# Expert gates and the causal mask move to VectorE in an eight-layer kernel on eight cores

## Chip, cores and metric

One Trainium2 chip, all 8 cores. Each core runs the same program on 4 of the 32 sequences (256 tokens of 128 features each) and does not talk to the others. The metric is device microseconds of the slowest core.

## What is computed

The reference is a stack of eight residual layers. Two of them matter here. The first layer is a causal attention with 16 heads of width 8 and a tanh cap on the scores:

```
scores = einsum('bqhd,bkhd->bhqk', q, k) / sqrt(8)
scores = tanh(scores / 50.0) * 50.0
scores = where(tril, scores, -inf)
y = einsum('bhqk,bkhd->bqhd', softmax(scores), v) @ w_o
```

The layers 6 and 8 (called g1 and g2 in the kernel) attend from head to head inside one token and then mix eight dense experts, all of them used for every token:

```
gate = softmax(h2 @ Wg + bg)                 # 8 gates per token
combined = einsum('btd,edf,bte->btf', h2, We, gate)
x = x + combined
```

The others are a LoRA mixture (twice), an uncausal attention, a gated delta rule (d and s in the kernel) and a gated linear recurrence (h).

## The kernel before

**Lanes.** The four sequences of a core are four lanes. Each lane has its own buffers (`bands`, `arena`, `x`, `x1`, `VX`, `small`) and two banks of PSUM, `BANK` and `BANK + 1`. A lane's program is a generator for each engine that yields between steps; the tables `ORDER` say, engine by engine, of which lane the next step is taken. So every engine's program is one fixed sequence of instructions in which four lanes are interleaved, and an instruction that waits for a semaphore holds up all that stands behind it on its engine. PE is TensorE, ACT is ScalarE, DVE is VectorE, POOL is GpSimd, and SP issues the DMAs.

**The causal attention (a).** PE makes the scores of one head, keys on the partitions (L451, `pe_attend`). ACT takes the tanh (L494), and after four heads one exp over all four (L501, `act_attend`). POOL then multiplies the blocks on the diagonal by a triangle of zeros and ones, two heads at a time (L638): 128x512 elements, 8 times a lane. PE multiplies by the values and sums the denominators, four heads at a time (L478), once both pairs are masked. The buffer `PR` holds eight heads, so ACT's tanh of head n waits for PE's product of head n - 8.

**The layers g1 and g2 (`g_layer`).** Behind the norms, PE makes queries, keys and values (L1130, L1139). DVE multiplies them element by element to products of 128x2048, twice for the scores (L1107) and twice with the softmaxed scores for the values (L1117, and L1279 adds the two halves); PE sums these products by matmuls with the identity (L1147 and L1157). Then come the output projection (L1162), a norm (L342 is its matmul), the gate logits (L1167) and a softmax of 16 numbers per token on DVE (L1292 to L1300). The experts follow in four rounds, two for each tile of 128 tokens:

- PE multiplies one token tile by the weights of four experts, 128x512 into `BANK + 1` (L1177). The next round uses the same bank, so it waits until this one has been read.
- ACT scales the four experts' results by their gates, one 128x128 instruction each, from PSUM to `gated` in `bands` (L1220).
- PE adds the four scaled results into the token tile by four matmuls with the identity (L1193); in g2 another such matmul first adds x (L1188). The four of round r are issued behind the expert matmul of round r + 1.

There are 2 layers x 4 lanes x 4 rounds = 32 rounds. A float32 matmul shows as two records in the profile. DVE adds the result to x (L1305), and behind g2 ACT copies it out (L1402) and SP stores it.

```
e.wait_ge(*after(L + "experts", r + 1))
for n in range(4):
    ins = e.activation(gated[:, r, n, :], ps[:, BANK + 1, n * P:(n + 1) * P], ACT.Identity, bias=ZERO, scale=small[:, 3, expert:expert + 1])
ins.then_inc(sem(L + "gated"), 1)
```

**Function tables.** ACT loads another table whenever its next function is not in the one it holds (L237); tanh and exp of the attention share one, ln and exp of the norms another.

## Time and profile before

| | us |
|---|---|
| median of 3 runs (600.3 to 602.42) | 602.36 |
| the profiled execution's own time | 600.93 |
| its span on the slowest core (core 4) | 599.2 |
| spans of all cores | 590.9 to 599.2 |
| TensorE busy | 500.2 (83%) |
| VectorE busy | 358.1 (60%) |
| ScalarE busy | 329.5 (55%) |
| GpSimd busy | 120.3 (20%) |

The span runs from the first to the last instruction on a core; 1.7 us of the execution lie around it. Busy times are unions, so two overlapping instructions of one engine count once. The shares are averages over eight layers with different limits, and are read stage by stage below.

### The profile page before, as it was taken

Reading aid. Unit: us, or ns where it says so; the run is one execution under the profiler, and the core shown is the slowest. Engines: PE = TensorE matmul, PEld = TensorE weight load, DVE = VectorE, ACT = ScalarE, POOL = GpSimd, SP = SyncE. Lnnn points to the kernel's source line nnn. Section 1 sums busy time; section 2 is a strip of 40 time slices with the busy share of each in tenths; the row PEclk is TensorE's granted clock in tenths of the full one; section 3 lists DMA queues with packets and bytes.
Section 4 is the critical chain, followed back from the end, with each engine's and each line's share of the span. In section 5 each row is a group of like instructions: output and inputs, shape, how many; then the busy total and the mean of one; then the engine's idle time right before and its main releaser. Section 6 shows DMA issues by size and latency. Waiting matters only on the chain.

```text
span 599.2 us, 15590 instructions; the slowest of 8 cores (590.9 to 599.2 us)
## 1 busy us (share of the span) xinstructions
PE 500.2 (83%) x6776; PEld 338.8 (57%) x6776; DVE 358.1 (60%) x861; ACT 329.5 (55%) x690; POOL 120.3 (20%) x96
## 2 busy tenths in 40 slices
PE   6757777985797998977866697999999899899895
PEld 3422344661453443555645575877777677687673
DVE  4690000489795757476526547579667588699630
ACT  3457999750457575742150022216778987834564
POOL 9924767111136542300000000000000000000000
PEclk9755899896699998985589676999999999989999
DMA  7465000044503001112101100000000000000000
GB/s 183 150 146 119 2 2 1 2 103 117 98 3 94 16 5 19 21 23 39 21 4 22 21 4 3 1 3 2 1 0 2 0 1 2 0 2 9 1 10 18
DMA packets 33872, 18.99 MB, mean 32 GB/s; under 512 B 19148, under 2 KB 32652, under 8 KB 32972
## 3 DMA queue, kind: packets, MB, share of 16 engines
q1 hardware_dynamic: 33804, 18.00, 13.5%
q8 instruction: 53, 0.87, 0.6%
q14 instruction: 15, 0.12, 0.1%
HBM read 11.18 MB, written 6.72 MB: 30 GB/s over the span
## 4 chain that ended last, share of the span: by engine, by line
PE 50%; ACT 15%; DVE 15%; DMA 11%; issue 6%; SPq 2%; POOL 1%; ACTq 0%; DVEq 0%
PE ps L1147 10%; PE ps L899 6%; PE ps L1157 4%; PE ps L1177 4%; DMA bands<-q_out 4%; PE ps L478 4%; ACT arena L494 3%; DVE arena L793 3%; PE ps L1193 3%; ACT bands L1220 3%; DVE bands L1107 2%; PE ps L451 2%; ACT arena L501 2%; PE ps L342 2%; DMA row_sb<-rows_dram 2%
## 5 line engine op out<-in xcount | busy, mean ns | idle before, releaser
L1147 PE MATMUL ps<-bands,const_sb 128*128 128x256 f32 x256 | 65.9, 411 | 5.4 <-DVE bands L1107 5.2
L451 PE MATMUL ps<-bands 128*128 128x256 bf16 (+1 forms) x256 | 47.1, 284 | 18.5 <-ACT arena L494 9.3
L1220 ACT ACTIVATE bands<-ps,eps,small 128x128 f32<-128x128 f32 x128 | 47.8, 456 | 26.6 <-PE ps L1177 15.4
L1147 PEld LDWEIGHTS ps<-bands,const_sb 128*128 128x128 f32 x256 | 51.4, 206 | 16.1 <-DVE bands L1107 7.9
L503 ACT ACTIVATE arena<-ps,eps 128x512 f32<-128x512 f32 x64 | 42.7, 684 | 24.6 <-PE ps L451 24.4
L815 POOL TENSOR_TENSOR arena<-arena 128x512 f32<-128x512 f32 x32 | 40.7, 1290 | 72.5 <-PE ps L478 41.7
L899 PE MATMUL ps<-arena,bands 32*32 32x16 f32 (+1 forms) x1984 | 32.8, 200 | 24.6 <-issue 14.6
L899 PEld LDWEIGHTS ps<-arena,bands 32*32 32x32 f32 x1984 | 26.1, 118 | 39.4 <-issue 23.5
L638 POOL TENSOR_TENSOR arena<-arena,const_sb 128x512 f32<-128x512 f32 x32 | 39.8, 1270 | 28.1 <-ACT arena L501 28.1
L793 DVE TENSOR_REDUCE arena<-ps 128x2 f32<-128x512 f32 x64 | 40.9, 685 | 6.8 <-PE ps L746 6.5
L451 PEld LDWEIGHTS ps<-bands 128*128 128x128 bf16 x256 | 17.7, 101 | 48.3 <-ACT arena L494 18.4
L1107 DVE TENSOR_TENSOR bands<-arena,ps 128x2048 f32<-128x2048 f32 x16 | 35.9, 2282 | 8.6 <-PE ps L1139 8.6
L377 DVE TENSOR_TENSOR arena<-ps,arena 128x256 f32<-128x256 f32 x20 | 8.3, 420 | 51.1 <-ACT arena L356 51.1
L1177 PE MATMUL ps<-w_sb,arena 128*128 128x512 f32 x64 | 33.6, 609 | 5.2 <-ACT bands L1220 5.0
L1117 DVE TENSOR_TENSOR bands<-VX,ps 128x2048 f32<-128x2048 f32 x16 | 36.5, 2281 | 0.1
L478 PE MATMUL ps<-arena,VX 128*32 128x256 f32 (+1 forms) x512 | 34.9, 376 | 0.3 <-POOL arena L638 0.3
L342 PE MATMUL ps<-arena,const_sb 128*128 128x256 f32 x88 | 30.7, 440 | 5.2 <-ACT arena L348 3.6
L746 PE MATMUL ps<-bands 128*128 128x256 bf16 x128 | 26.5, 313 | 8.7 <-DMA bands<-q_out 4.9
L1157 PE MATMUL ps<-const_sb,bands 128*128 128x128 f32 x256 | 32.8, 277 | 0.1
L1157 PEld LDWEIGHTS ps<-const_sb,bands 128*128 128x128 f32 x256 | 31.1, 192 | 1.3 <-DVE bands L1279 0.4
L494 ACT ACTIVATE arena<-ps 128x384 f32<-128x384 f32 x64 | 27.5, 526 | 4.1 <-PE ps L451 4.0
L339 PE MATMUL ps<-x,const_sb 128*128 128x256 f32 x64 | 23.5, 463 | 3.9 <-DVE x L1095 2.0
(268 smaller groups left out, 1008.8 us busy)
## 6 DMA issues: line engine op xcount, KB each, us to landing
bands<-q_out SPq DMA_DIRECT2D x8, 384.0 KB, 5.4
w_sb<-weights_dram SPq DMA_DIRECT2D x1, 2284.0 KB, 17.7
q_out<-arena SPq DMA_DIRECT2D x8, 192.0 KB, 2.4
bands<-k_out SPq DMA_DIRECT2D x4, 384.0 KB, 5.4
const_sb<-consts_dram SPq DMA_DIRECT2D x1, 1360.0 KB, 10.2
q_out<-arena SPq DMA_DIRECT2D x8, 128.0 KB, 2.2
k_out<-arena SPq DMA_DIRECT2D x4, 192.0 KB, 2.3
x<-x_dram_in SPq DMA_DIRECT2D x4, 128.0 KB, 3.9
```

What stands on the lines that cost most here:

```text
L342: pe.matmul(half(3), K("mean"), sq, start=True, stop=True).then_inc(sem(ph + "variance"), 1)
L451: ins = pe.matmul(ps[:, BANK, t * SEQ:(t + 1) * SEQ - lo], KX[:, hk, t * P:(t + 1) * P], QX[:, h, lo:SEQ], start=True, stop=True)
L478: ins = pe.matmul(ps[STRIP * g:STRIP * (g + 1), BANK + 1, (where - 2) * SEQ + lo:(where - 1) * SEQ], lhs, rhs, start=(i == 0 and t == 0 an ...
L494: act.activation(PR[:, n % RING, 0:width], scores, ACT.Tanh, scale=scale / CAP).then_inc(sem(L + "capped"), 1)
L503: act.activation(PR[:, n % RING, 0:width], scores, ACT.Exp, scale=scale, bias=ZERO)\
L793: e.tensor_reduce(neg_max[:, :, n], ps[:, BANK + n % 2, :].rearrange("p (t k) -> p t k", t=TT), AX_X, ALU.max, negate=True).then_inc(sem(" ...
L899: ins = pe.matmul(out[two], lhs[two], rhs[two], skip_group_check=True, **flags)
L1107: return eng_.tensor_tensor(products[t].rearrange("p (d h g) -> p d h g", h=HEADS, g=HEADS), q_tok[:, t].rearrange("p h d -> p d h").unsqu ...
L1147: ins = e.matmul(half(t), K("ident"), products[t][:, d * SEQ:(d + 1) * SEQ], start=(k == 0 and d == 0), stop=(d == HD - 1), skip_group_che ...
L1157: ins = e.matmul(half(1)[:, t * P:(t + 1) * P], products[t][:, n * P:(n + 1) * P], K("ident"), start=(t == 0 and n == 0), stop=(n == sums ...
L1177: e.matmul(ps[:, BANK + 1, :], xn[:, t * P:(t + 1) * P], W("g_e", quad * 4 * P, (quad + 1) * 4 * P), start=True, stop=True)\
L1220: ins = e.activation(gated[:, r, n, :], ps[:, BANK + 1, n * P:(n + 1) * P], ACT.Identity, bias=ZERO, scale=small[:, 3, expert:expert + 1])
```

## The change

ACT no longer takes part in the expert rounds. DVE does all four rounds of a lane: one multiplication of 128x512 from PSUM by the gates, broadcast over the 128 columns of each expert, and after every second round one addition of the two rounds of a token tile in place. PE therefore mixes only four blocks a token tile in place of eight. DVE also applies the causal mask, four heads in one instruction of 128x1024, 4 times a lane; POOL had done it 8 times a lane. The tables are new for all five engines.

```diff
+GATED_ON_DVE = (0, 1, 2, 3)
 ORDER = dict(
-    pe=("01010123230011232200110313222330300001010100000012012030000001230120111000001112123123100001111122222300"
+    pe=("01010123230011232200110313223233000001010100000012031200000001230120110111100002123010110101112300122212"
...
-    pool_pairs=[("a_masked", HEADS // 2), ("b_summed", HEADS // 2)],
-    dve_heads=[("b_row_max", HEADS)],
+    pool_pairs=[("b_summed", HEADS // 2)],
+    dve_heads=[("a_masked", QUADS), ("b_row_max", HEADS)],
...
-                    pe.wait_ge(*after(L + ("masked" if causal else "summed"), 2 * m))
+                    if causal:
+                        pe.wait_ge(*after(L + "masked", m))
+                    else:
+                        pe.wait_ge(*after(L + "summed", 2 * m))
...
+                    tri = K("causal")[:, 0:P].unsqueeze(1).unsqueeze(1).broadcast_to([P, 4, TT, P])
+                    for quad in range(QUADS):
+                        yield 25 + 4 * quad + 4
+                        e.wait_ge(*after("a_exp", 4 * (quad + 1) // EXP_HEADS))
+                        n = 4 * quad % RING
+                        v = PR[:, n:n + 4, :].rearrange("p j (t k) -> p j t k", t=TT)[:, :, :, 0:P]
+                        e.tensor_tensor(v, v, tri, ALU.mult).then_inc(sem("a_masked"), 1)
...
+                def wait_gated(r):
+                    on_dve = sum(i <= r for i in GATED_ON_DVE)
+                    if r in GATED_ON_DVE:
+                        e.wait_ge(*after(L + "scaled", on_dve))
...
-                        if r:
-                            yield 40 + 1.5 * r
+                        if r and r % 2 == 0:
+                            yield 41.3 + 1.5 * r
+                            t = r // 2 - 1
+                            e.wait_ge(*after(L + "joined", t + 1))
...
                             for n in range(4):
-                                block, other = gated[:, r - 1, n, :], K("ident")
+                                block, other = gated[:, 2 * t, n, :], K("ident")
...
                     for r in range(2 * TT):
+                        if r in GATED_ON_DVE:
+                            continue
                         yield 41 + 1.5 * r
...
+                    for r in range(2 * TT):
+                        k = sum(i < r for i in GATED_ON_DVE)
+                        if r in GATED_ON_DVE:
+                            yield 41 + 1.5 * r
+                            if k == 0:
+                                e.wait_ge(*after(L + "gate"))
+                            e.wait_ge(*after(L + "experts", r + 1))
+                            e.tensor_tensor(gated[:, r, :, :], ps[:, BANK + 1, :].rearrange("p (e f) -> p e f", e=4),
+                                            small[:, 3, 4 * r:4 * r + 4].unsqueeze(2).broadcast_to([P, 4, P]), ALU.mult).then_inc(sem(L + "scaled"), 1)
+                        if r % 2:
+                            yield 41.9 + 1.5 * r
+                            wait_gated(r - 1)
+                            wait_gated(r)
+                            e.tensor_tensor(gated[:, r - 1, :, :], gated[:, r - 1, :, :], gated[:, r, :, :], ALU.add).then_inc(sem(L + "joined"), 1)
```

In the changed kernel the expert matmul is L1189, the identity matmuls L1199 and L1204, the scaling L1321, the addition L1327 and the mask L633; L1107, L1117 and L1279 of before are L1112, L1122 and L1292 there.

How the instructions now stand, at three places. First PE, the end of its program, the rounds of lane 3 in g2; the rows of before, from the first expert matmul of that lane on:

```order
L1177 MATMUL ps<-w_sb,arena 128x512 [waits lane3_dve_result]
L1177 MATMUL ps<-w_sb,arena 128x512 [waits lane3_act_gated]
L1188 MATMUL ps<-const_sb,x 128x128 [waits lane3_dve_result]
L1193 MATMUL ps<-bands,const_sb 128x128 x4
L1177 MATMUL ps<-w_sb,arena 128x512 [waits lane3_act_gated]
L1193 MATMUL ps<-bands,const_sb 128x128 x4
L1177 MATMUL ps<-w_sb,arena 128x512 [waits lane3_act_gated]
L1188 MATMUL ps<-const_sb,x 128x128
L1193 MATMUL ps<-bands,const_sb 128x128 x4
L1193 MATMUL ps<-bands,const_sb 128x128 [waits lane3_act_gated]
L1193 MATMUL ps<-bands,const_sb 128x128 x3
```

and of the change:

```order
L1189 MATMUL ps<-w_sb,arena 128x512 [waits lane3_dve_result]
L1189 MATMUL ps<-w_sb,arena 128x512 [waits lane3_dve_gated] x2
L1199 MATMUL ps<-const_sb,x 128x128 [waits lane3_dve_result,lane3_dve_joined]
L1204 MATMUL ps<-bands,const_sb 128x128 x4
L1189 MATMUL ps<-w_sb,arena 128x512 [waits lane3_dve_gated]
L1199 MATMUL ps<-const_sb,x 128x128 [waits lane3_dve_joined]
L1204 MATMUL ps<-bands,const_sb 128x128 x4
```

Sixteen mixing matmuls became eight, and the first four now stand between the expert matmuls of rounds 2 and 3.

Second DVE in g2, between the normalisation of lane 3's softmaxed scores and its first halving of the value products. Before:

```order
L1270 RECIPROCAL small<-small 128x32 [waits lane3_dve_chain]
L1271 TENSOR_TENSOR VX<-VX,small 128x512 [waits lane3_dve_chain]
L1292 TENSOR_TENSOR small<-ps,row_sb 128x16 [waits lane2_pe_result]
L1117 TENSOR_TENSOR bands<-VX,ps 128x2048 [waits lane3_dve_chain]
L1294 TENSOR_REDUCE stat<-small 128x2 [waits lane2_dve_chain]
L1279 TENSOR_TENSOR bands<-bands 128x1024 [waits lane3_dve_chain]
```

and of the change:

```order
L1283 RECIPROCAL small<-small 128x32 [waits lane3_dve_chain,lane2_dve_result]
L1284 TENSOR_TENSOR VX<-VX,small 128x512 [waits lane3_dve_chain]
L1321 TENSOR_TENSOR bands<-ps,small 128x512 [waits lane1_pe_experts]
L1122 TENSOR_TENSOR bands<-VX,ps 128x2048 [waits lane3_dve_chain]
L1327 TENSOR_TENSOR bands<-bands 128x512 [waits lane1_dve_gated]
L383 SCALAR_TENSOR_TENSOR arena<-x_2,col_sb,arena 128x256 [waits lane2_act_result]
L1300 TENSOR_TENSOR x<-x,x_2 128x256
L1321 TENSOR_TENSOR bands<-ps,small 128x512 [waits lane1_pe_experts]
L1292 TENSOR_TENSOR bands<-bands 128x1024 [waits lane3_dve_chain]
```

Two scalings and an addition of lane 1's rounds stand there now. Between lane 3's pair of score products and its last halving, the program of the change has 8 scalings and 4 additions of the lanes 0 and 1; before there was none, since ACT had them.

Third DVE in the causal attention. Before, its program went from the last preparations of lane 3 straight to the end of lane 0's attention:

```order
L605 COPY VX<-ps 128x8x8 x3
L516 TENSOR_TENSOR arena<-ps,arena 128x256 [waits lane0_act_result]
L623 TENSOR_TENSOR x<-x,ps 128x256 [waits lane0_pe_result]
```

and in the change eight masks come first:

```order
L612 COPY VX<-ps 128x8x8 x3
L633 TENSOR_TENSOR arena<-arena,const_sb 128x8x128 [waits lane0_act_exp] x2
L633 TENSOR_TENSOR arena<-arena,const_sb 128x8x128 [waits lane1_act_exp]
L633 TENSOR_TENSOR arena<-arena,const_sb 128x8x128 [waits lane0_act_exp]
L633 TENSOR_TENSOR arena<-arena,const_sb 128x8x128 [waits lane2_act_exp]
L633 TENSOR_TENSOR arena<-arena,const_sb 128x8x128 [waits lane1_act_exp]
L633 TENSOR_TENSOR arena<-arena,const_sb 128x8x128 [waits lane0_act_exp]
L633 TENSOR_TENSOR arena<-arena,const_sb 128x8x128 [waits lane1_act_exp]
L523 TENSOR_TENSOR arena<-ps,arena 128x256 [waits lane0_act_result]
```

The masks left POOL's program, and the other eight follow among DVE's steps of the next layer. ACT's new sequence switches tables more often: 17 table loads in all where there were 15, both of the added ones in this attention.

## Rows read from the trace of the kernel before

**Rows 1.** The page, busy time of each engine over the span.
```profile
PE 500.2 (83%) x6776; PEld 338.8 (57%) x6776; DVE 358.1 (60%) x861; ACT 329.5 (55%) x690; POOL 120.3 (20%) x96
```

**Rows 2.** Windows: stretch in us, then busy us (count) of each engine, clock, DMA.
```profile
core 4: us, PE busy (x) PEld busy (x) DVE busy (x) ACT busy (x) POOL busy (x), PEclk, DMA share, GB/s
547.40:573.00 25.60, 22.24 (x128) 17.96 (x127) 19.48 (x32) 10.36 (x27) 0.00 (x0) 1.00 0.01 3
48.00:101.00 53.00, 41.91 (x562) 21.21 (x566) 0.84 (x2) 50.08 (x80) 35.91 (x29) 0.88 0.12 26
380.00:580.00 200.00, 190.18 (x1488) 151.45 (x1488) 147.59 (x249) 126.40 (x282) 0.00 (x0) 0.99 0.01 2
```

**Rows 3.** Waits of PE between 380 and 580 us, the three largest.
```profile
PE ps L1147 <- DVE bands L1107: 5.2, 4, 1.9
PE ps L1177 <- ACT bands L1220: 1.9, 2, 1.2
PE ps L342 <- ACT arena L348: 0.9, 1, 0.9
```

**Rows 4.** Groups of PE by line and shape, 380 to 580 us: busy us, mean ns.
```profile
L1193 PE MATMUL ps<-const_sb,bands 128*128 128x128 f32 x128 | 17.0, 275 | 0.0
...
L1193 PE MATMUL ps<-bands,const_sb 128*128 128x128 f32 x80 | 10.6, 275 | 0.0
```

**Rows 5.** Timeline, lane 3's rounds at the end: start us, us, engine line.
```profile
584.45 1.02 PE L1177 MATMUL ps<-w_sb,arena 128*128 128x512 f32 x2
584.52 0.17 DVE L1299 RECIPROCAL stat<-stat 128x2 f32<-128x2 f32 x1
...
585.57 1.50 ACT L1220 ACTIVATE bands<-ps,eps,small 128x128 f32<-128x128 f32 x4 [0.54 <-PE ps L1177]
587.13 0.30 PEld L1177 LDWEIGHTS ps<-w_sb,arena 128*128 128x128 f32 x2 [2.48 <-ACT bands L1220]
587.13 1.13 PE L1177 MATMUL ps<-w_sb,arena 128*128 128x512 f32 x2 [1.66 <-ACT bands L1220]
...
588.29 1.50 ACT L1220 ACTIVATE bands<-ps,eps,small 128x128 f32<-128x128 f32 x4 [1.22 <-PE ps L1177]
588.31 1.06 PE L1193 MATMUL ps<-bands,const_sb 128*128 128x128 f32 x8
...
595.29 1.16 PE L1193 MATMUL ps<-bands,const_sb 128*128 128x128 f32 x8 [0.48 <-ACT bands L1220]
```

**Rows 6.** Groups by line and shape: the new instructions' nearest rows, and what they replace.
```profile
L969 DVE TENSOR_TENSOR bands<-turn_ident,ps 128x512 f32<-128x512 f32 x4 | 2.7, 681 | 0.8 <-PE ps L899 0.8
L944 DVE TENSOR_TENSOR arena<-arena 128x512 f32<-128x512 f32 x4 | 2.8, 690 | 0.1
L1279 DVE TENSOR_TENSOR bands<-bands 128x1024 f32<-128x1024 f32 x16 | 19.5, 1220 | 0.1
L1117 DVE TENSOR_TENSOR bands<-VX,ps 128x2048 f32<-128x2048 f32 x16 | 36.5, 2281 | 0.1
L1220 ACT ACTIVATE bands<-ps,eps,small 128x128 f32<-128x128 f32 x128 | 47.8, 456 | 26.6 <-PE ps L1177 15.4 <-DVE small L1300 11.2
L638 POOL TENSOR_TENSOR arena<-arena,const_sb 128x512 f32<-128x512 f32 x32 | 39.8, 1270 | 28.1 <-ACT arena L501 28.1
L237 ACT ACT_TABLE_LOAD x15 | 19.2, 1283 | 2.8 <-PE ps L342 1.8 <-PEq L1600 0.7
```

**Rows 7.** The chain of waits between 84 and 98 us: start us, us, what.
```profile
86.32 1.58 ACT arena L501
87.91 0.07 issue
87.97 7.45 POOL arena L638 x6
95.42 0.04 issue
95.47 1.51 PE ps L478 x32
```

**Rows 8.** Windows of 4 and 20 us, columns as in Rows 2.
```profile
520.00:524.00 4.00, 2.06 (x8) 1.12 (x7) 3.71 (x4) 3.90 (x8) 0.00 (x0) 1.00 0.00 0
524.00:528.00 4.00, 4.00 (x12) 3.24 (x12) 4.00 (x7) 0.54 (x1) 0.00 (x0) 0.59 0.00 0
...
400.00:420.00 20.00, 20.00 (x277) 15.99 (x276) 18.40 (x34) 9.80 (x26) 0.00 (x0) 1.00 0.01 2
520.00:540.00 20.00, 18.05 (x90) 14.61 (x89) 18.82 (x26) 9.54 (x21) 0.00 (x0) 0.91 0.01 1
```

75 lines of the change are left out of this document (34 added, 41 removed).

## The prediction

> **What bounds the kernel now.** I read the busy shares first, then windows of 20 us over the span, then, for the stretches that the change touches, the waits, the groups by line and the timeline.
>
> Over the whole span TensorE (PE) is the fullest engine, with 500.2 of 599.2 us, but VectorE (DVE) at 358.1 and ScalarE (ACT) at 329.5 are not far behind [rows 1], so the answer has to come from the stages. The reader should see three of them.
>
> The expert layers g1 and g2 fill 380 to 580 us. PE is busy for 190.18 of these 200 us, DVE for 147.59, ACT for 126.40 [rows 2], and PE's largest wait in them is 5.2 us for DVE's score products; for ACT's scalings it waits only 1.9 us [rows 3]. This stretch is bound by the work of PE, and by the order in which four lanes hand it over.
>
> The end, from 584 us on, is lane 3's four expert rounds alone. They follow each other every 2.72 us on average (584.45 to 587.13 is the first step): expert matmul, ACT's four scalings of 1.50 us, next expert matmul, and PE sits idle for part of each [rows 5]. This is bound by latency.
>
> The causal attention, 48 to 101 us, has ACT busy for 50.08 of 53 us, POOL for 35.91, and DVE for 0.84 [rows 2]. ACT bounds it; once the chain of waits goes for 7.45 us through six masks in a row on POOL [rows 7].
>
> **The change, part by part.**
>
> *Mixing matmuls.* PE loses half of its identity matmuls. Those of 380 to 580 us cost 17.0 + 10.6 = 27.6 us of busy time [rows 4]; half of it is 13.8 us. PE is the bound there, so I count it in full: -13.8.
>
> *The last rounds.* A round of the change is the expert matmul, then one DVE multiplication of 128x512 out of PSUM. The nearest row has the same shape and source, 0.681 us [rows 6]. With 1.16 us from the start of the matmul to the start of the scaling, and 0.06 us back to PE, both read from [rows 5] (587.13 to 588.29, and 587.07 to 587.13), a round takes 1.16 + 0.68 + 0.06 = 1.90 us in place of 2.72. I lay it out from the same start, scaling at 585.57: it ends at 586.25, the next two at 588.15 and 590.05; the first token tile's matmuls (1.44 us, with the one that adds x) now stand between the expert matmuls of rounds 2 and 3 and push the last one to about 590.75, so its scaling ends at 592.6. The addition of two rounds (0.69 us by the nearest row [rows 6]) and the last four matmuls (1.16) end at 594.5, where before they ended at 596.45 [rows 5]: -2.0. The addition is a link that was not there, and it eats a third of what the shorter rounds give.
>
> Of ScalarE against VectorE for this job the Trainium skill has a rule that speaks against this term, in its page VectorE: DVE Perf Modes, in the section on the TRN2 errata: a read from PSUM costs VectorE 120 cycles at 0.96 GHz plus one for each element, ScalarE 172 at 1.2 GHz. That is 0.658 us for the one DVE multiplication, and 0.25 us for each of ACT's four. The trace agrees for DVE (0.681) and not for ACT, whose four take 1.50 us together and 0.456 each; by the page's figure a round would be shortened by 0.3 us only and the sum would come out some 1.5 us smaller. The trace decides.
>
> *DVE's new work in g1 and g2.* 28 of the 32 scalings (all but lane 3's last four) x 0.681 = 19.1 us and 14 of the 16 additions x 0.690 = 9.7 us fall ahead of the end [rows 6]. DVE goes from 147.59 to 176.4 us; PE from 190.18 to 176.4 as well. In the 186.2 us that would be left of this stretch, both would have to be 95% busy, each waiting for the other. What this costs no row shows directly. It is bounded by the fullest slices of before: where DVE had 18.40 of 20 us, PE had all of its 20; where DVE had 18.82, PE had 18.05, that is 90% [rows 8]. With the first ratio nothing is lost; with the second PE's 176.4 us take 195.5, a loss of 9.3. And one place is named in the code: between lane 3's score products and its last halving in g2, DVE's program now holds 8 scalings and 4 additions of other lanes, 8 x 0.68 + 4 x 0.69 = 8.2 us, where DVE had 25.60 - 19.48 = 6.1 us of idle time [rows 2]; so at least 2.1 us come onto the path. I take +5, the middle, since the slice at 90% is of this very stage and the other of one in which lanes are not at the same step. Ends: 0 and +9.3.
>
> *The mask.* 16 DVE masks of 128x1024 at 1.22 us by the nearest row replace 32 of 1.27 us on POOL [rows 6]. They lie in a stretch where DVE is empty [rows 2], so they take nothing from DVE's other work. ACT sets the pace there, so most of the shorter masks is hidden; on the path I count the one place in the chain, 7.45 us that become 3 x 1.22 = 3.7 [rows 7]: -3.8, with 0 and -7.5 as ends. Against it ACT's new order has two more table loads of 1.283 us in the engine that bounds this stage [rows 6]: +2.6. Net -1.2. If DVE were not empty, each mask would hold up PE's four-head product; it is.
>
> *ACT without scalings*, 47.8 us less [rows 6], is worth nothing by itself: its cover is PE, which barely waited for it. POOL is now empty until the second attention, nothing waits behind it. No DMA is added or moved past another.
>
> *The new tables* also move steps of the stages that nothing else touches. I cost that at 0, with 6 us either way as ends: a few waits of the size of [rows 3].
>
> **Sum**, against the profiled execution: 600.93 - 13.8 - 2.0 - 1.2 + 5 = 588.9 us. That execution lies 1.4 us below the median of the three runs shown (602.36); from the median it would be 590.4. I forecast 589.6.
>
> **Rivals.**
>
> *PE's freed time comes back as waits.* DVE at 95% in a fixed order is as good as a bound. Crowding then costs its upper end and lane 3 pays part of the 8.2 us again: 588.9 - 5 + 9.3 + 4 = 597. For it: PE waited for DVE more than for anyone [rows 3]. Against it: slices with DVE at 92% and PE at 100% exist [rows 8]. Range 593 to 602.
>
> *Everything fits.* The crowding costs nothing, and the laid-out order also takes waits out of other stages: 588.9 - 5 - 6 = 578. For it: ACT's freed time lets a lane's norms and softmax run at once, and the lanes' attention phases start further apart. Against it: two engines at 95% each.
>
> *Slower: rounds stuck behind DVE's long products.* A scaling that stands behind a 128x2048 product comes up to 2.28 us late [rows 6], and PE, in fixed order, stands at the next expert matmul because both share one bank. ACT had nothing of that length there. With 28 rounds ahead of the last four, the gain of 17.0 us (13.8 + 2.0 + 1.2) is gone when PE loses 0.61 us in each, and at 1 us in each the time is 600.93 - 17.0 + 28 = 612; I put the rival at 608. It gets worse where PE's clock falls: after a slice with PE busy 2.06 of 4 us the next 4 us were granted 0.59 of the clock, near the lower level of 1.2 GHz [rows 8]. Against it: other lanes' steps stand between the rounds of a lane in many places, and PE waited only 1.9 us for these scalings before.
>
> *The change does not do what it says* I rule out: the order shows the scalings gone from ACT and 64 mixing matmuls gone from PE.
>
> **How the numbers follow.** Forecast 589.6, with 584 to 594 as its own range: 0.54. PE's time comes back as waits: 0.20. Everything fits: 0.15. Slower: 0.11. The range of 577 to 601 holds the first three but for the far end of the lowest (0.05) and of the second (0.03), and leaves out the last. A measurement of this kernel can tell about 0.5%, 3 us, from no change, so faster means under 599.3. That takes the forecast, the case where everything fits and 0.12 of the second case: 0.81. Within 0.5% lies most of what is left of the second and a little of the last: 0.09. Slower: 0.10.
>
> **What would show it.** In the changed profile the identity matmuls should cost some 17 us in all and no longer 34, and the last rounds should follow each other every 1.9 us with a scaling of 0.68. Between g1's first rounds and the end, PE and DVE should both be about 95% busy, with PE's waits for DVE at about 10 to 15 us in sum. In the causal attention POOL should be idle and ACT as full as before. I am wrong if PE's busy time falls by 17 us and the span by under 6: then the waits have moved to DVE's scalings or products, and the waits of PE name them. I am wrong on the other side if the span falls by over 22: then other stages got shorter, which the windows of 120 to 380 us would show.

## The result: slower by 1.4%

The changed kernel takes 609.96 us, median of four runs (608.82 to 611.01), beside 602.04 for the kernel before in the same comparison. The ratio is 1.0137, with a 95% interval of 1.0108 to 1.0166. The forecast was 589.6 us with a range of 577 to 601, so the result lies outside it and on the other side.

### The profile after

The page, busy time of each engine over the span of 607.0 us (core 5, the slowest):

```profile
PE 494.1 (81%) x6648; PEld 328.3 (54%) x6648; DVE 407.1 (67%) x925; ACT 288.7 (48%) x564; POOL 80.5 (13%) x64
```

Beside [rows 1] the work went where the change sends it: DVE has 49.0 us more, ACT 40.8 less, POOL 39.8 less. PE has only 6.1 us less, though its mixing fell by more, as the groups by line and shape over the whole span show (partitions x elements, count | busy us, mean ns | idle before and its releaser):

```profile
L1321 DVE TENSOR_TENSOR bands<-ps,small 128x512 f32<-128x512 f32 x32 | 21.9, 686 | 9.2 <-PE ps L1189 9.0
L1327 DVE TENSOR_TENSOR bands<-bands 128x512 f32<-128x512 f32 x16 | 11.0, 688 | 0.8
L633 DVE TENSOR_TENSOR arena<-arena,const_sb 128x1024 f32<-128x1024 f32 x16 | 19.6, 1224 | 36.1 <-ACT arena L508 36.1
L241 ACT ACT_TABLE_LOAD x17 | 21.8, 1283 | 1.0 <-PEq L1627 0.7
L1204 PE MATMUL ps<-const_sb,bands 128*128 128x128 f32 x64 | 8.6, 278 | 1.0 <-DVE bands L1327 1.0
L1204 PE MATMUL ps<-bands,const_sb 128*128 128x128 f32 x64 | 9.3, 293 | 0.0
```

Every new instruction costs what the nearest row had said: 686 ns for the scaling (681), 688 for the addition (690), 1224 for the mask (1220) [rows 6]. What a piece costs by itself was never the difficulty of this case.

The windows, as in [rows 2] and [rows 8] (stretch, then busy us and count of PE, its weight loads, DVE, ACT, POOL, then the granted clock):

```profile
48.00:101.00 53.00, 41.26 (x478) 21.22 (x478) 19.27 (x30) 49.36 (x80) 0.00 (x0) 0.84 0.14 27
380.00:580.00 200.00, 180.35 (x1155) 137.20 (x1154) 174.51 (x288) 90.47 (x175) 0.00 (x0) 0.98 0.01 2
520.00:540.00 20.00, 16.24 (x81) 12.76 (x82) 18.88 (x19) 4.18 (x9) 0.00 (x0) 0.91 0.00 1
540.00:560.00 20.00, 18.73 (x101) 15.16 (x100) 19.56 (x28) 3.94 (x9) 0.00 (x0) 1.00 0.00 1
560.00:580.00 20.00, 16.54 (x82) 12.19 (x81) 18.58 (x34) 3.16 (x8) 0.00 (x0) 0.84 0.02 7
...
547.60:579.50 31.90, 28.23 (x142) 21.05 (x141) 30.07 (x56) 5.70 (x13) 0.00 (x0) 0.91 0.02 5
```

Between 520 and 580 us DVE is busy for 57.0 of 60 us and PE for 51.5. The last row is the stretch from the end of lane 3's last score product of g2 to the end of its last value product. The same stretch of the kernel before is this row:

```profile
551.90:571.70 19.80, 17.81 (x99) 13.95 (x98) 13.68 (x27) 9.97 (x26) 0.00 (x0) 1.00 0.00 1
```

It took 19.8 us with 13.68 of them on DVE, and now takes 31.9 with 30.07. DVE has 16.4 us more to do in it, and only 6.1 us of idle time to do it in, of which it still leaves 1.8. But less than half of the 16.4 us is scalings and additions, as DVE's groups of the two stretches show, before first:

```profile
L1117 DVE TENSOR_TENSOR bands<-VX,ps 128x2048 f32<-128x2048 f32 x2 | 4.6, 2284 | 0.0
```

```profile
L1122 DVE TENSOR_TENSOR bands<-VX,ps 128x2048 f32<-128x2048 f32 x4 | 9.1, 2279 | 0.0
L1321 DVE TENSOR_TENSOR bands<-ps,small 128x512 f32<-128x512 f32 x8 | 5.5, 682 | 0.0
L1327 DVE TENSOR_TENSOR bands<-bands 128x512 f32<-128x512 f32 x3 | 2.1, 687 | 0.0
```

Seven scalings (the eighth begins as the stretch ends) and three additions are 6.8 us. Most of the rest is lane 2: both of its value products and its softmax now stand behind lane 3's score products, where the tables of before had the value products ahead of them. So the two stretches do not hold the same work, and the milestone "last score product" comes early in the changed kernel partly because lane 2's products were put behind it.

The waits of PE from 380 to 580 us, beside [rows 3] (us in total, times, longest):

```profile
PE ps L1159 <- DVE bands L1112: 5.5, 4, 2.3
PE ps L1151 <- DVE arena L1252: 3.2, 2, 1.7
PE ps L1199 <- DVE bands L1327: 2.2, 2, 1.7
PE ps L346 <- ACT arena L355: 1.9, 2, 1.5
PE ps L1189 <- DVE bands L1321: 1.4, 3, 0.7
```

The largest wait is the old one. What is new is spread over small ones: projections for which DVE prepares (L1252), additions (L1327), scalings (L1321).

Where the time went is read from lane 3's milestones on DVE, taken from the timelines of both kernels, in us from the start of the span:

| lane 3 | before | after | difference |
|---|---|---|---|
| r layer's last step (x) | 419.1 | 413.2 | -5.9 |
| g1's last step (x) | 496.7 | 486.6 | -10.1 |
| h's last step (x) | 535.3 | 530.5 | -4.8 |
| g2, last score product ends | 551.9 | 547.6 | -4.3 |
| g2, last value product ends | 571.7 | 579.5 | +7.8 |
| g2, gates ready | 584.9 | 595.3 | +10.4 |
| end of the span | 599.2 | 607.0 | +7.8 |

The changed kernel is 10 us ahead after g1 and loses all of it and more between there and lane 3's gates, most of it in lane 3's g2: 33.0 us from its last score product to its gates have become 47.7. Behind the gates it wins 2.6 us back. The last rounds in the timeline (start, us, engine and line), to be laid beside [rows 5]:

```profile
594.37 1.12 PE L1189 MATMUL ps<-w_sb,arena 128*128 128x512 f32 x2 [0.68 <-DVE small L1308]
...
595.61 0.69 DVE L1321 TENSOR_TENSOR bands<-ps,small 128x512 f32<-128x512 f32 x1 [0.33 <-PE ps L1189]
...
597.52 0.69 DVE L1321 TENSOR_TENSOR bands<-ps,small 128x512 f32<-128x512 f32 x1 [1.22 <-PE ps L1189]
...
602.19 0.69 DVE L1327 TENSOR_TENSOR bands<-bands 128x512 f32<-128x512 f32 x1
...
603.26 1.06 PE L1204 MATMUL ps<-bands,const_sb 128*128 128x128 f32 x8
```

A round takes 1.91 us (595.61 to 597.52).

### The profile page after: what moved, and what is told of

Its sections match the earlier page's. It is cut to its first block, busy times and chain, and to the rows that moved or that the text cites. A ratio compares the mean times of both kernels' runs of the same rounds, so it can differ in the third digit from the quotient of the medians.

```text
span 607.0 us, 15252 instructions; the slowest of 8 cores (600.2 to 607.0 us)
## 1 busy us (share of the span) xinstructions
PE 494.1 (81%) x6648; PEld 328.3 (54%) x6648; DVE 407.1 (67%) x925; ACT 288.7 (48%) x564; POOL 80.5 (13%) x64
## 4 chain that ended last, share of the span: by engine, by line
PE 40%; DVE 26%; ACT 15%; issue 10%; DMA 8%; SPq 1%; POOL 0%; DVEq 0%; ACTq 0%
PE ps L904 7%; PE ps L1159 6%; PE ps L485 3%; ACT arena L501 3%; DMA bands<-q_out 3%; DVE bands L1112 3%; PE ps L1169 3%; PE ps L1189 3%; PE ps L455 2%; ACT L241 2%; PE ps L343 2%; DVE arena L798 2%; PE ps L346 2%; ACT arena L508 2%; PE ps L1204 2%
## 5 line engine op out<-in xcount | busy, mean ns | idle before, releaser
L1159 PE MATMUL ps<-bands,const_sb 128*128 128x256 f32 x256 | 63.7, 396 | 5.5 <-DVE bands L1112 5.5
L455 PE MATMUL ps<-bands 128*128 128x256 bf16 (+1 forms) x256 | 46.9, 283 | 18.1 <-ACT arena L501 11.3
L1159 PEld LDWEIGHTS ps<-bands,const_sb 128*128 128x128 f32 x256 | 48.9, 197 | 13.5 <-DVE bands L1112 6.4
L904 PE MATMUL ps<-arena,bands 32*32 32x32 f32 (+1 forms) x1984 | 36.6, 210 | 11.9 <-issue 7.8
L904 PEld LDWEIGHTS ps<-arena,bands 32*32 32x32 f32 x1984 | 30.7, 134 | 25.7 <-issue 18.2
L455 PEld LDWEIGHTS ps<-bands 128*128 128x128 bf16 x256 | 19.3, 103 | 45.9 <-ACT arena L501 19.7
L633 DVE TENSOR_TENSOR arena<-arena,const_sb 128x1024 f32<-128x1024 f32 x16 | 19.6, 1224 | 36.1 <-ACT arena L508 36.1
L904 PE MATMUL ps<-bands 32*32 32x32 f32 (+1 forms) x1504 | 31.6, 245 | 11.0 <-issue 11.0
L485 PE MATMUL ps<-arena,VX 128*32 128x256 f32 (+1 forms) x512 | 37.5, 391 | 2.5 <-DVE arena L633 2.5
L1189 PE MATMUL ps<-w_sb,arena 128*128 128x512 f32 x64 | 34.8, 626 | 3.8 <-DVE bands L1321 3.1
L1112 DVE TENSOR_TENSOR bands<-arena,ps 128x2048 f32<-128x2048 f32 x16 | 35.8, 2279 | 2.3 <-PE ps L1151 2.3
L1122 DVE TENSOR_TENSOR bands<-VX,ps 128x2048 f32<-128x2048 f32 x16 | 36.5, 2280 | 0.1
L904 PEld LDWEIGHTS ps<-bands 32*32 32x32 f32 x1504 | 27.1, 140 | 15.9 <-issue 15.8
L1321 DVE TENSOR_TENSOR bands<-ps,small 128x512 f32<-128x512 f32 x32 | 21.9, 686 | 9.2 <-PE ps L1189 9.0
## 6 DMA issues: line engine op xcount, KB each, us to landing
w_sb<-weights_dram SPq DMA_DIRECT2D x1, 2284.0 KB, 15.4
```

Source lines behind the costliest of these rows:

```text
L455: ins = pe.matmul(ps[:, BANK, t * SEQ:(t + 1) * SEQ - lo], KX[:, hk, t * P:(t + 1) * P], QX[:, h, lo:SEQ], start=True, stop=True)
L485: ins = pe.matmul(ps[STRIP * g:STRIP * (g + 1), BANK + 1, (where - 2) * SEQ + lo:(where - 1) * SEQ], lhs, rhs, start=(i == 0 and t == 0 an ...
L904: ins = pe.matmul(out[two], lhs[two], rhs[two], skip_group_check=True, **flags)
L1112: return eng_.tensor_tensor(products[t].rearrange("p (d h g) -> p d h g", h=HEADS, g=HEADS), q_tok[:, t].rearrange("p h d -> p d h").unsqu ...
L1159: ins = e.matmul(half(t), K("ident"), products[t][:, d * SEQ:(d + 1) * SEQ], start=(k == 0 and d == 0), stop=(d == HD - 1), skip_group_che ...
L1189: e.matmul(ps[:, BANK + 1, :], xn[:, t * P:(t + 1) * P], W("g_e", quad * 4 * P, (quad + 1) * 4 * P), start=True, stop=True)\
```

## The experiments

Each kernel was timed against the kernel before on the same chip. The ratio is to the kernel before; 0.01 of it is 6.0 us:

| | what it is | ratio, 95% interval |
|---|---|---|
| e1 | before, mask on DVE | 1.0001 (0.9984 to 1.0017) |
| e2 | the whole change, steps in the order of before | 1.0290 (1.0263 to 1.0317) |
| e3 | changed kernel, g2's gates back on ACT | 1.0250 (1.0229 to 1.0270) |
| e4 | changed kernel's order, all gates on ACT | 1.0505 (1.0486 to 1.0525) |
| e5 | e2, DVE's new instructions cut to 64 elements | 1.0056 (1.0032 to 1.0081) |
| e6 | changed kernel, cut in the same way | 1.0056 (1.0036 to 1.0076) |
| e7 | changed kernel, mixing matmuls cut to 16 columns | 1.0271 (1.0239 to 1.0303) |
| e8 | before, only lane 3's last rounds on DVE | 0.9970 (0.9951 to 0.9989) |
| e9 | before, mixing matmuls cut to 16 columns | 1.0151 (1.0121 to 1.0182) |
| e10 | changed kernel, each mixing matmul twice | 1.0336 (1.0307 to 1.0366) |
| e11 | e2 without the addition, PE mixes eight blocks | 1.0075 (1.0053 to 1.0097) |
| e12 | e8, expert products in two banks | 0.9925 (0.9899 to 0.9951) |
| e13 | before, half of the mixing left out | 1.0005 (0.9980 to 1.0030) |
| e14 | e2 without the addition, PE mixes four blocks | 1.0204 (1.0159 to 1.0250) |
| e15 | changed kernel without the addition | 1.0151 (1.0114 to 1.0189) |
| e16 | e12, lane 2's last rounds on DVE too | 0.9883 (0.9850 to 0.9916) |
| e17 | e14, each mixing matmul twice | 1.0342 (1.0309 to 1.0375) |
| e18 | e2, each mixing matmul twice | 1.0439 (1.0392 to 1.0486) |

The kernels cut or left short in e5, e6, e7 and e9 leave out part of the gated sum, e13, e14, e15 and e17 leave out half of it, and e10, e17 and e18 add what they mix twice.

The ratio mixes three parts of a core's time, which the profiled execution of each kernel gives on all eight cores: up to lane 3's last step of the r layer (mean of the cores, us), from there to lane 3's gates of g2 (lowest and highest of the cores), and from the gates to the end:

| | up to r's end | r's end to gates | gates to end |
|---|---|---|---|
| before | 415.5 | 165.8 to 165.9 | 14.2 to 14.3 |
| changed | 410.2 | 180.2 to 182.3 | 11.7 to 11.8, two cores 14.2 and 14.7 |
| e2 | 417.9 | 179.1 to 183.1 | 12.6 to 14.3 |
| e3 | 409.3 | 184.0 to 185.7 | 15.6 to 16.8 |
| e4 | 410.0 | 197.9 to 202.7 | 15.6 to 15.9 |
| e5 | 418.1 | 168.9 to 173.5 | 10.7 to 10.8 |
| e9 | 415.8 | 165.7, three cores 169.0 to 172.1 | 18.1 to 18.4 |
| e11 | 417.8 | 170.9, one core 172.6 | 10.8 to 10.9 |
| e13 | 417.0 | 163.9 to 164.0 | 14.7 to 14.8, two cores 15.7 and 18.1 |
| e14 | 418.7 | 175.8 to 181.9 | 11.7 to 11.8 |
| e17 | 418.0 | 180.4 to 187.6 | 14.3 to 14.5 |

The first part differs by up to 10 us between the cores of one execution. The second does not differ by more than 0.1 us in the kernel before and in e13, so it tells far smaller differences than the ratio does.

Two theories at the start: A, DVE's own time in g1 and g2 pushes the lanes' steps back; B, the new tables lose the time and the change itself gains.

"In the order of before" means that the steps that both kernels have keep the sequence of the kernel before on every engine, and the new DVE steps (and PE's mixing once a tile) stand in between where their inputs were estimated to be ready. What these runs cost holds for that one choice of places.

### e1: the mask alone

```diff
-pool_pairs=[("a_masked", HEADS // 2), ("b_summed", HEADS // 2)],
-dve_heads=[("b_row_max", HEADS)],
+pool_pairs=[("b_summed", HEADS // 2)],
+dve_heads=[("a_masked", QUADS), ("b_row_max", HEADS)],
```

> The mask alone on VectorE, with the order of the kernel before kept for every other step; gates on ScalarE. My prediction's term: -3.8 us in the chain, no added table load, so 598 to 602. Theory A (VectorE's work in g2 is what costs) and theory B (the new order costs) both want this at or just below the kernel before, 598 to 602. If the mask itself were the cause, it would be 605 or more.

601.61 us against 601.61, as both theories allow. The mask is worth nothing, and ACT fills that stage with or without it (48.72 of 53 us in e1, 50.08 before).

### e2 to e4: the change and the order, crossed

e2 puts the whole change under the order of before. e3 and e4 keep the order of the changed kernel and give gates back to ACT:

```diff
-GATED_ON_DVE = (0, 1, 2, 3)
+GATED_ON_DVE = {(layer, lane): rounds}   # e3: () in g2; e4: () in g1 and g2
```

> The whole change, but every step that both kernels share stands in the order of the kernel before, and only the new steps of VectorE are put in where their inputs are ready. Theory A (scalings and additions crowd VectorE while all lanes are in g2, so lane 3 waits): still slower than before, 606 to 618. Theory B (the new tables bring lane 0 thirty us late out of the delta rule and bunch the lanes): the old order keeps the lanes apart and the change pays, 588 to 598.

> The changed kernel and its order, but in g2 ScalarE scales again and TensorE mixes all eight blocks; g1 stays on VectorE. Theory A: the 16 scalings and 8 additions leave VectorE where it is fullest, lane 3 gets from its score products to its gates in about 35 us in place of 47.7, the last rounds take 2.6 us longer and TensorE has 8.5 us more: 596 to 602. Theory B: the order is what costs, and TensorE's 8.5 us come on top: 608 to 616.

> The order of the changed kernel with the mask on VectorE, but all gates of g1 and g2 on ScalarE. It is the tables alone with the mask. Theory A: the order is neutral or good by itself, and TensorE has the old 500 us again: 597 to 604. Theory B: 612 to 625, since TensorE's work is back and the bad order stays.

The results are 618.43, 617.04 and 632.29 us. Theory B falls with e2: without the new tables the change is slower still, by a little more than A had it. But A in its simple form fails too, in e3: DVE has 14 us less to do than in the changed kernel, and the time rises by 7. The four runs form a cross: ACT's gates cost nothing in the old order and 5% in the new one, DVE's gates cost 2.9% in the old order and 1.4% in the new. With DVE's gates the new tables give back half of what the gates cost; with ACT's they cost 5%.

The three parts say where. The new tables bring lane 3 to the end of its r layer 5 to 8 us earlier, whoever has the gates (409.3 to 410.2 us, beside 415.5 before and 417.9 in e2; in the two runs with cut instructions in this order, e6 and e7, it is 414), and in these runs that is the whole of their gain: from there to the gates the changed kernel needs as long as e2 (181.5 and 180.2 us in the mean). With ACT's gates they lose at least 32 us in that part (e4). And of e3's 7 us over the changed kernel, about 3 lie in that part and 3 to 4 behind the gates, where lane 3's last rounds are ACT's again.

Where e2 loses is seen against e1, whose sequence it shares: lane 3's r layer ends at 419.4 (e1: 420.2), its g1 at 505.0 (497.8), its last value product of g2 at 591.2 (572.8).

### e5 and e6: DVE's new instructions cut short

```diff
-e.tensor_tensor(gated[:, r, :, :], ps[:, BANK + 1, :].rearrange("p (e f) -> p e f", e=4),
+e.tensor_tensor(gated[:, r, :, 0:16], ps[:, BANK + 1, :].rearrange("p (e f) -> p e f", e=4)[:, :, 0:16],
```

(and the addition in the same way).

> The kernel of e2 (the change in the order of before, 618.4 us) with DVE's new scalings and additions cut to 16 of each block's 128 columns, with the same waits and the same places in the order; it leaves out that part of the gated sum. Theory A (the 31 us of DVE time itself push back lane 3's products and its other steps; e2 loses 9 us in g1 and 9 in g2 while it is 1.5 ahead before): with it gone the change shows the 13.8 us of PE, so 588 to 598 us. Theory B (the hand-overs that the order adds, PE to DVE for each round, make the loss, however short the instruction is): 610 to 618 us.

> The changed kernel (610.0 us) with the same cut of DVE's scalings and additions to 16 of 128 columns; leaves out that part of the gated sum. Theory A (DVE is what bounds the last stage, 93 to 98% busy from 520 to 580 us): 590 to 600 us. Theory C (the new tables set the time by their places, since giving the g2 gates back to ACT moved lane 3's products by nothing): 605 to 610 us.

In e5 the scalings fall to 221 ns and the additions to 219, 21 us of DVE's time in all (406.5 to 385.5). The ratio falls by 2.3%, 14 us: DVE's time is most of what e2 loses, as A has it. But A also expected the gain of PE's removed work to appear once DVE was out of the way, 588 to 598 us, and e5 is at 607.5. It is still slower than the kernel before, which has twice the mixing on PE. In the new order the same cut gives 0.8% (606.94 us), which is what theory C had, the places in the order. So a second question stood open: what is PE's removed work worth?

### e7, e9 and e10: PE's mixing made cheaper, and dearer

```diff
-ins = e.matmul(token_tile, block, other, start=(L == "g1_" and r == 1 and n == 0),
+ins = e.matmul(token_tile[:, 0:16], block, other[:, 0:16], start=(L == "g1_" and r == 1 and n == 0),
```

> The changed kernel with PE's 128 mixing matmuls cut to 16 of 128 columns each (from 17.9 us to an estimated 8 to 10, worked out from their 280 ns and the 195 ns of the 16-column ones of L904); leaves out most of the sum's columns. Theory A (DVE bounds the g stages, PE's freed time is worth nothing): within 2 us of the changed kernel, 608 to 611 us. Rival (PE is still what bounds them): 600 to 605 us.

> The kernel before (603 us in the last comparison) with nothing changed but its 256 mixing matmuls of L1193, each cut to 16 of 128 columns; leaves out most of the gated sum. PE's work falls by some 15 to 20 us (34.1 us at 275 ns, the short ones estimated at 120 to 160 ns each). The premise of the prediction (PE's busy time in 380 to 580 us sets the time, so work taken off it comes back): 585 to 593 us. Theory A2 (PE's work in the mixing lies beside waits that other engines set, or the clock falls when PE does less): 600 to 605 us.

620.21 and 609.85 us: e7 and e9 miss every case of their expectations, and do not test what they were made for. The cut matmuls are no shorter, as the groups of e9 show:

```profile
L1193 PE MATMUL ps<-bands,const_sb 128*128 128x16 f32 x128 | 20.8, 300 | 0.1
...
L1193 PE MATMUL ps<-const_sb,bands 128*128 128x16 f32 x128 | 15.5, 253 | 0.0
```

36.3 us for sixteen columns, and 34.1 (17.1 and 17.0) for 128 over the whole span of the kernel before: in this kernel the price of such a matmul is not in its columns. The first group is g2's and holds the stretches with a fallen clock; g1's, at a granted clock of 0.99 to 1.00, went only from 275 to 253 ns. Their weight loads (128x128) take 254 and 191 ns in the same view. e9 is slower because the granted clock fell in the last 40 us: 0.66 between 560 and 580 us and 0.77 between 580 and 600 on its slowest core, where the kernel before had 1.00 in both. Five of its cores reach the gates in the time of the kernel before (165.7 us), three take 169.0 to 172.1, and all eight need 4 us more behind the gates.

e10 goes the other way and issues each of the changed kernel's mixing matmuls twice.

> The changed kernel (610.0 us) with each of its 128 mixing matmuls issued twice in a row, 17.9 us more of PE work; the gated sum is doubled by it. If PE's work counts: 622 to 632 us. Theory A2 (cutting PE's work cost 8 us in e7 and the granted clock went from 0.875 to 0.857, so more work should raise the clock): 603 to 612 us.

621.10 us, next to the first case. PE's work counts in that direction: 14.9 us more of mixing (32.8 in place of 17.9) cost 2.0%, 12 us.

### e8: the last rounds alone

```diff
+GATED_ON_DVE = {..., ("g2_", 3): (0, 1, 2, 3)}   # all others ()
```

> The kernel before with nothing but lane 3's four rounds of g2 on DVE (scaled, added and mixed once a tile), in the order of before. The term of the last rounds alone: 2 us off and 1 us of PE work less, so 598 to 600.5 us. If the last rounds give nothing outside the changed order: 601 to 603 us.

The ratio says 1.8 us off, as forecast, and from the gates to the end all eight cores take 12.1 us in place of 14.2. The term of the last rounds is right, and needs nothing else of the change.

### e13: half of PE's mixing, and nothing else

```diff
 for n in range(4):
...
-    ins = e.matmul(token_tile, block, other, start=(L == "g1_" and r == 1 and n == 0),
-                   stop=(r % 2 == 0 and n == 3), skip_group_check=True)
+    if r % 2 == 0:
+        ins = e.matmul(token_tile, block, other, start=(L == "g1_" and r == 2 and n == 0), stop=(n == 3), skip_group_check=True)
```

> The kernel before with the mixing of each token tile's first round left out (128 of the 256 matmuls of L1193, 17 us of PE; those of the second round stay where they are), nothing added to DVE and the order unchanged; leaves out half of the gated sum. If PE's removed work comes back as the prediction has it (81%, 13.8 of 17): ratio 0.975 to 0.981. If the fixed order and the waits of the other engines keep it: 0.992 to 1.002. If the granted clock falls with it and costs more than it saves: above 1.002.

602.38 us, the second case. This is the run that decides the prediction's largest term. PE is relieved of as many mixing matmuls as in the change (128 records, 15.4 us of busy time: 18.7 are left of 34.1), DVE of nothing, and the time does not move. The windows of both kernels, each on its slowest core:

```profile
400.00:580.00 180.00, 170.36 (x1088) 135.25 (x1087) 134.12 (x226) 122.53 (x274) 0.00 (x0) 0.99 0.01 2
```

and of e13:

```profile
400.00:580.00 180.00, 162.25 (x990) 122.83 (x989) 135.24 (x226) 122.55 (x274) 0.00 (x0) 1.00 0.01 2
```

In the same 180 us DVE and ACT do the same work (134 and 135 us, 122.5 and 122.6), and so stand at the same place of their programs; PE is busy for 8.1 us less and idles for it. Its waits in this stretch:

```profile
PE ps L1147 <- DVE bands L1107: 6.1, 4, 1.9
PE ps L1177 <- ACT bands L1221: 2.9, 3, 1.2
PE ps L1157 <- DVE bands L1280: 1.7, 4, 0.5
PE ps L339 <- DVE x L1306: 1.5, 2, 1.0
PE ps L1332 <- DVE bands L1394: 1.1, 1, 1.1
```

The first two are each 1 us longer than in [rows 3], and the other three do not stand there: at places where PE used to arrive late it now arrives early and waits. From the end of lane 3's r layer to its gates e13 needs 163.9 us on every core, the kernel before 165.8. So 1.9 us of PE's freed time do come back, against the 13.8 forecast. Behind the gates six cores lose 0.5 us of it, and the core that sets the time loses more than all. Lane 3's rounds on core 0 in the timeline:

```profile
588.46 1.12 PE L1177 MATMUL ps<-w_sb,arena 128*128 128x512 f32 x2 [1.66 <-ACT bands L1221]
...
591.18 2.07 PE L1177 MATMUL ps<-w_sb,arena 128*128 128x512 f32 x2 [1.38 <-ACT bands L1221]
```

and its granted clock around the second (windows of 4 us):

```profile
588.00:592.00 4.00, 2.17 (x5) 1.18 (x6) 0.00 (x0) 1.91 (x6) 0.00 (x0) 0.80 0.00 0
592.00:596.00 4.00, 4.00 (x12) 2.59 (x11) 0.00 (x0) 1.51 (x4) 0.00 (x0) 0.50 0.00 0
```

The same matmul takes 1.12 us and, at 0.50 of the clock, the lower level of 1.2 GHz, 2.07. Ahead of it PE had been busy for 2.17 of 4 us, and the clock had been down once before (0.62 between 584 and 588 us). What tips it is not shown: core 1 was as little busy (2.62 and 1.95 us of 4 from 584 and from 588 us) and kept 1.00.

### e11, e14, e15: the addition taken apart

e11 lets DVE scale all rounds and PE mix eight blocks a tile at the places of before. e14 is e2 with this edit, e15 the changed kernel with it:

```diff
-e.wait_ge(*after(L + "joined", t + 1))
+wait_gated(2 * t)
+wait_gated(2 * t + 1)
...
-e.tensor_tensor(gated[:, r - 1, :, :], gated[:, r - 1, :, :], gated[:, r, :, :], ALU.add).then_inc(sem(L + "joined"), 1)
```

> The kernel of e2 (the change in the order of before, ratio 1.029) with DVE scaling all rounds but adding nothing, so that PE mixes eight blocks a tile as before: 11.0 us less of DVE, 17 more of PE, no wait for an addition. Theory A (DVE's time is what costs, PE's is worth little): the additions' share of e2's loss goes, ratio 1.012 to 1.020. If it is the scaling's hand-over that costs and the addition nothing: 1.025 to 1.035. If PE's time counts as predicted: above 1.035.

> The kernel of e2 (the change in the order of before, ratio 1.029) with DVE's additions left out and PE's half mixing waiting for the scaling of both rounds instead; leaves out half of the gated sum. Against e11 (1.0075) it has 17 us less of PE, against e2 it lacks 11.0 us of DVE and the wait for it. If the addition's DVE time and wait are what turn e11 into e2 and PE's work is worth its 13.8: 0.980 to 0.990. If PE's removed work is worth little here: 1.003 to 1.012. If it is the later start of the mixing that costs (it now waits for both rounds): 1.015 to 1.025.

> The changed kernel (ratio 1.0137) with DVE's additions left out in the same way; leaves out half of the gated sum. If the additions are the cost in the new order too: 0.995 to 1.004. If the new order is set by places and PE's work, as e3 and e10 suggest: 1.006 to 1.012.

Three steps lead from the kernel before to e2. All scalings on DVE: +0.75% (e11, below all that was expected of it), 22 us of DVE time for 4.5 us. Half the mixing off PE and moved behind both rounds of a tile: +1.3% more (e14), the third case, the later start of the mixing. The additions: +0.9% more (e2), 11.0 us of DVE time for 5 us. Work was taken off PE in the middle step, and the time rose by 8 us. The steps are no fixed prices: shortening the scalings and additions in e5 gave back 2.3%, more than the 0.75 and 0.9% that they cost here. Behind the gates e11 takes 10.9 us, less than e8 (12.1) and the changed kernel (11.7): in the last rounds, too, the addition costs more than the matmuls that it saves. In the new order the additions cost nothing that can be told (e15: 1.0151 without, 1.0137 with; above both cases).

### e17 and e18: is it the clock?

In e14 and e2 the granted clock is lower where they lose. Two causes fitted the middle step: the clock, which PE's thinner work lets fall, or the place of the mixing. Both runs give PE its removed work back at e14's and e2's own places, by issuing each block twice:

```diff
-for n in range(4):
+for i, n in enumerate((0, 1, 2, 3, 0, 1, 2, 3)):
```

> The kernel of e14 (ratio 1.0204) with each of its 128 mixing matmuls issued twice in a row at the same place, behind the same waits: PE's work is again that of e11 and of the kernel before; the sum it computes is another one. If the fallen clock is what e14 pays: the clock of 400 to 600 us back at 0.98 to 0.99 and the ratio at 1.005 to 1.014, less than e14 with 17 us more of PE work. If the place of the mixing and its waits are the cause: 1.020 to 1.040, as the work is added on top.

> The kernel of e2 (ratio 1.029) with each mixing matmul issued twice in the same way; the gated sum is doubled. If the clock is the cause: 1.012 to 1.024, since the additions' time and wait stay. If not: 1.029 to 1.050.

They rose by 1.4 and 1.5% over e14 and e2: the second case, the place and its waits. Windows from 400 to 600 us on the slowest core, e11 first:

```profile
400.00:600.00 200.00, 183.78 (x1158) 144.48 (x1156) 155.26 (x266) 87.78 (x171) 0.00 (x0) 0.99 0.01 3
```

then e14, then e17:

```profile
400.00:600.00 200.00, 173.75 (x998) 132.04 (x996) 151.69 (x259) 87.42 (x171) 0.00 (x0) 0.93 0.01 2
```

```profile
400.00:600.00 200.00, 176.37 (x1050) 136.57 (x1050) 147.15 (x247) 85.93 (x167) 0.00 (x0) 0.95 0.01 2
```

e17 does the work of e11, instruction for instruction on DVE and ACT and in number on PE, and takes 2.7% longer, 16 us. What differs is where it stands: in e11 four mixing matmuls follow each expert matmul but the first, and lie beside DVE's scaling; in e14 and e17 the two expert matmuls of a token tile have no mixing between them, all of it waits for both rounds, and seven of the 32 scalings stand one to three steps elsewhere on DVE. The waits of PE behind 400 us show what moved, in e11:

```profile
PE ps L1207 <- DVE bands L1355: 4.1, 4, 1.8
...
PE ps L1156 <- DVE arena L388: 0.8, 1, 0.8
PE ps L348 <- DVE x L1457: 0.7, 1, 0.7
```

and in e14:

```profile
PE ps L1156 <- DVE arena L388: 3.3, 1, 3.3
PE ps L348 <- DVE x L1455: 2.9, 1, 2.9
PE ps L348 <- DVE x L1364: 2.8, 1, 2.8
```

The wait for the scalings themselves is as long in both (4.1 and 4.0 us). What grew are the waits at the next layer's norm (L348, L388), which starts from x and x comes from the mixing. The clock did not return with the work on the slowest core (0.99 in e11, 0.95 in e17). The other cores of e17 part the clock from the place. Its core 2, then its core 4:

```profile
420.00:600.00 180.00, 156.56 (x828) 121.77 (x827) 132.36 (x225) 82.93 (x160) 0.00 (x0) 0.98 0.01 2
```

```profile
420.00:600.00 180.00, 157.02 (x786) 121.67 (x785) 129.19 (x213) 81.12 (x157) 0.00 (x0) 0.94 0.01 2
```

Core 2 kept the clock (0.98; e11's cores have 0.98 to 1.00) and still takes 180.4 us from the end of r to the gates, where e11 takes 170.9, and 172.6 on one core: 8 to 9.5 us are the place of the mixing and the seven scalings, at nearly the same clock. Core 4, with 0.94, takes 187.6, another 7.2. Behind the gates the place costs another 3.5 us (14.4 against 10.9). What the seven scalings do in this is not shown.

### e12 and e16: what the last rounds can give

```diff
+bank = 1 if r % 2 else BANK + 1      # lane 0's bank, free by then
...
+e.wait_ge(*afters[0]("g2_gated"))    # ahead of round 1
+experts(1)
+... the two products of x with the identity here ...
+wait_gated(0); experts(2)
+wait_gated(1); experts(3); mixed(0)
```

> The kernel of e8 (lane 3's last four rounds on DVE, ratio 0.997) with those rounds' expert products written in turn to two banks, the second being lane 0's which is free by then, and the two products of x with the identity ahead of the first mixing. With two banks a round should take what PE or DVE takes and not their sum (1.92 us a round in e8): 2 to 3 us less than e8, ratio 0.990 to 0.994. If something else sets the pace of the last rounds: 0.996 to 0.998.

> The kernel of e12 (ratio 0.9925) with lane 2's last four rounds scaled by DVE as well (PE still mixes their eight blocks a tile). In e12's chain those rounds stand from 567.9 to 587.2 us, each 1.5 us of ACT and 1.1 of PE; DVE's 0.69 in place of 1.5 saves 0.8 us a round where the chain holds: 0.987 to 0.991. If DVE's steps of lane 3 are pushed back by as much: 0.992 to 0.996.

Both hold: 596.69 and 594.85 us, with the full computation. Of e16's 2.5 us over e12 the parts show only 0.8 (165.3 us in place of 165.8 from the end of r to the gates, and 8.8 in place of 9.1 behind them); the rest is not told from chance. e16 beats the kernel before by 1.2% (ratio 0.9850 to 0.9916) and the changed one by 2.5. Its end in the timeline:

```profile
583.09 1.88 PE L1207 MATMUL ps<-w_sb,arena 128*128 128x512 f32 x4
...
584.22 1.48 DVE L1393 TENSOR_TENSOR bands<-ps,small 128x512 f32<-128x512 f32 x2 [0.38 <-PE ps L1207]
...
588.71 1.16 PE L1213 MATMUL ps<-bands,const_sb 128*128 128x128 f32 x8 [0.69 <-DVE bands L1399]
```

From the first expert matmul to the last mixing it takes 6.8 us (583.09 to 589.87), where the kernel before takes 12.0 [rows 5] and the changed kernel 10.0.

## Why the prediction was wrong, step by step

**Mixing matmuls, -13.8: this step failed.** The work went as computed (17.9 us of mixing are left of 34.1), and almost none of the time came back: e13 removes it alone and changes the time by 0.0% (-0.2 to +0.3), where the term asked for -2.3; in the part of g1 to g2 it gains 1.9 us. I had called PE the bound of 380 to 580 us because it was busy for 95% of it. In a fixed order with four lanes that share is no proof: DVE and ACT each reach the same steps at the same time with or without PE's work, and the freed time turns into waits. Waits of 5.2, 1.9 and 0.9 us [rows 3] had looked like three small numbers; they were the sign that other engines come last at PE's steps, and that PE's slack was used up by work that nobody waited for. PE's work does count upwards, 12 us for 14.9 in e10. From the end of r to the gates the forecast added up to -8.8 (-13.8 + 5), and the changed kernel measures +14.4 to +16.4 there.

**The last rounds, -2.0: right.** e8 measured -1.8 alone. A round takes 1.91 us (1.90 predicted), and from gates to end the kernel takes 11.7 in place of 14.3; on two cores, where the clock fell to 0.61 and 0.63 between 588 and 596 us, it takes 14.2 and 14.7.

**Crowding of DVE, +5 with +9.3 as end: too small.** In the order of before, the scalings cost 4.5 us, the additions 5, and mixing once a tile behind both rounds 8; with the last rounds' gain in the sum, 17.4. I had priced crowding as DVE's time against PE's, and nothing for the mixing that starts later, though the order that I showed has it there. At the place that I named I counted the new instructions of lanes 0 and 1 (8.2 us) and overlooked lane 2's value products and softmax, which the new table puts there too: DVE has 16.4 us more work between lane 3's score products and its last value product of g2, and the stretch is 12.1 us longer, where I gave 2.1 as its least. In the order of before the same stretch grows only from 19.9 us (e1) to 24.0 (e2), so of that kernel's loss this place holds 4.1 us; most of it is spread over g1, h and the start of g2.

**The mask, -1.2: near in size, by luck.** The mask alone is worth 0 (e1, -0.2 to +0.2%), not -3.8: the time on the chain did not come back in a stage that ACT paces. The two table loads were there (17 for 15), but no run tells what they cost apart from the tables; that the sum came near rests on two terms of opposite sign.

**The new tables, 0 with 6 either way: wrong.** They give 1.5% against the same change in the old order (1.0290 to 1.0137), 9 us, and give it ahead of the g layers: lane 3 ends its r layer at 410.2 us in place of 417.9. They are no independent term: with the gates left on ACT the same tables cost 5% (e4).

**The forecast's own mark** was "I am wrong if PE's busy time falls by 17 us and the span by under 6". PE's busy time fell by 6.1 only, so the mark did not apply as written. The rest was taken up by other matmuls that got longer: the tiny ones of the recurrent layer (L899 before, L904 after) take 36.6 and 31.6 us in place of 32.8 and 24.8, with 0.50 to 0.59 of the clock between 300 and 360 us (0.74 to 0.83 before), a stretch that the change does not touch but its tables do. Between 380 and 580 us PE is busy for 90% and DVE for 87%, where the forecast wanted about 95% of both.

**The rivals.** "Slower" came true in sign, and its 608 us was near by luck, not by its mechanism: PE's waits at the expert matmuls for DVE's scalings sum to 3.1 us from 385 us on, not to 0.6 in each of 28 rounds. "PE's freed time comes back as waits" had the right mechanism with too small a share: nearly all of it came back, not a part. That next to nothing of the 13.8 us is gained, that DVE's cost comes on top and that the later mixing costs 8 us more, no case of mine had added up. Taken apart by the runs, the result is 600.9 + 17.4 (e2: 4.5 + 8 + 5) - 9 (the tables) = 609.3 us. This is the measured difference divided among its steps, in one order of taking them, and no second forecast of it.

On the Trainium skill's rule in VectorE: DVE Perf Modes, section on the TRN2 errata, the trace after agrees for DVE with 0.686 us (an estimate of 0.658 by the page). For ACT's scaling of a PSUM source, of which the changed kernel has none left, the trace before stands: 0.456 us measured, where an estimate by the page's figures gives 0.25. The prediction followed the trace, and e8 shows that this was right: with the page's figure the last rounds would have given an estimated 0.5 us, and they gave 1.8.

## What to carry to other kernels

Before counting an engine's removed work as time, take it out alone, in place, and measure: 15 us off an engine that was 95% busy gave 1.9 us in its stretch and nothing in the time of the slowest core. And measure a stretch between two steps of one lane on every core: here it repeats within 0.1 us where the time of the whole scatters by several. In a hand-ordered program of several lanes, ask who comes last at each of the engine's steps; work that lies beside another engine's hand-over cost nothing here, and the same work moved behind a later signal cost 8 to 9.5 us at nearly the same clock, the seven moved scalings included (e11 and core 2 of e17). Such a change pays where one lane is left alone and the rounds are a plain chain: there shorter links (VectorE's one scaling for ScalarE's four) and a second bank gave 7 us by the ratio and 5.9 by the parts (e16), at the end of the program, where few steps of other lanes are left.
